# State-space stage of an eight-core kernel: squares of the step sizes on ScalarE, every product with C on VectorE, nothing on GpSimd

**Trace summary.** How to read it: one execution, slowest core, us unless ns; L and a number is a source line. 1 busy time by engine, 2 the same in 40 slices (tenths; PEclk the granted TensorE clock), 3 DMA queues, 4 the chain that set the end, 5 groups by cost and what they waited for, 6 DMA issues and landing times. The chain is left out here.

```text
span 1092.1 us, 12173 instructions; the slowest of 8 cores (1087.3 to 1092.1 us)
## 1 busy us (share of the span) xinstructions
PE 767.5 (70%) x4392; PEld 295.0 (27%) x4392; DVE 556.1 (51%) x999; ACT 500.0 (46%) x545; POOL 340.9 (31%) x324
## 2 busy tenths in 40 slices
PE   0526999679998999898128666656446652599897
PEld 0311342233233323233013211111033310144335
DVE  0400444274526443443654899999957152265123
ACT  0024759476885787785113754545303300244410
POOL 0012423342453336333110665646604420000001
PEclk9957989899999999899558877887667955699989
DMA  3611212200220122000220000000001423000000
GB/s 85 157 48 48 76 29 77 73 4 19 62 102 2 28 63 91 2 1 1 83 84 1 1 0 1 0 0 1 0 4 44 119 75 88 18 2 3 1 0 20
DMA packets 44468, 41.24 MB, mean 38 GB/s; under 512 B 18480, under 2 KB 37040, under 8 KB 43988
## 3 DMA queue, kind: packets, MB, share of 16 engines
q1 hardware_dynamic: 44392, 40.29, 12.7%
HBM read 33.01 MB, written 7.27 MB: 37 GB/s over the span
## 5 line engine op out<-in xcount | busy, mean ns | idle before, releaser
L1223 ACT ACTIVATE b_E<-b_psS,itau 128x1024 f32<-128x1024 f32 (+1 forms) x320 | 307.6, 1035 | 114.8 <-PE b_psS L1129 59.3
L1253 POOL TENSOR_TENSOR b_E<-b_E,visible 128x256 f32<-128x256 f32 (+1 forms) x160 | 151.6, 962 | 222.8 <-ACT b_E L1223 213.6
L1129 PE MATMUL b_psS<-b_Q,b_K 98*128 98x512 f16 (+3 forms) x768 | 176.2, 345 | 40.0 <-issue 18.7
L1149 PE MATMUL b_psO<-b_E,b_V 128*9 128x512 f32 (+3 forms) x1408 | 150.6, 503 | 9.1 <-POOL b_E L1253 9.0
L1817 POOL TENSOR_TENSOR p_sq<-p_u 128x1024 f32<-128x1024 f32 x32 | 97.2, 3045 | 79.5 <-DVE p_u L1841 79.5
L1861 DVE TENSOR_TENSOR_SCAN p_st<-p_st,p_sq 128x1024 f32<-128x1024 f32 x32 | 119.8, 3745 | 0.0
L1736 PE MATMUL p_psZ<-Bp,ident_bf 128*128 128x512 bf16 x192 | 68.4, 476 | 63.5 <-DVE p_u L1841 59.5
L1129 PEld LDWEIGHTS b_psS<-b_Q,b_K 98*128 98x128 f16 x768 | 62.8, 101 | 172.6 <-issue 72.2
L2446 ACT ACTIVATE ao_E<-ao_psS 128x1024 f32<-128x1024 f32 (+2 forms) x48 | 42.3, 882 | 117.6 <-PE ao_psS L2382 117.6
L2460 DVE TENSOR_REDUCE ao_mx<-ao_psM 128x1 f32<-128x512 f32 (+1 forms) x80 | 54.5, 691 | 74.7 <-PE ao_psM L2394 39.1
L1283 DVE COPY b_OT<-b_psO 128x512 f32<-128x512 f32 x32 | 22.0, 686 | 116.2 <-PE b_psO L1149 116.2
(11 more groups left out here) (262 smaller groups left out, 1110.3 us busy)
## 6 DMA issues: line engine op xcount, KB each, us to landing
b_Q<-q SPq DMA_DIRECT2D x36, 256.0 KB
x<-in_x SPq DMA_DIRECT2D x3, 1024.0 KB, 10.7
b_Q<-q SPq DMA_DIRECT2D x24, 128.0 KB
b_K<-k SPq DMA_DIRECT2D x36, 64.0 KB
q<-b_qp SPq DMA_DIRECT2D x16, 128.0 KB
k<-p_k_parts SPq DMA_DIRECT2D x4, 384.0 KB, 3.3
x<-k SPq DMA_DIRECT2D x3, 384.0 KB
v<-p_vx SPq DMA_DIRECT2D x2, 544.0 KB, 3.5
```

What stands on the lines that cost most here:

```text
L1129: last = pe.matmul(out[:, h, :], K[g][0:ROWS, 0, kt * P:(kt + 1) * P], Q[g][0:ROWS, h0 + h, qc * CH + q0:(qc + 1) * CH], start=True, stop= ...
L1149: last = pe.matmul(psO[s % 2][row:row + M, q0:CH], v[:, kt, 0, :], e[:, h, :], start=kt == 0, stop=kt == (qc + 1) * TPC - 1)
L1223: act.activation(view(E[t % E_RING], B_JOBS[t]), view(slot(("scores", t)), B_JOBS[t]), ACT.Exp, scale=c.itau[:, 2:3]).then_inc(e_ready, 1)
L1253: last = pool.tensor_tensor(e, e, c.visible[:, :].unsqueeze(1).broadcast_to([P, B_JOBS[t][2], P]), ALU.mult)
```

**Old kernel.**

| what | before |
|---|---|
| time, median of 3 runs | 1088.31 us (1087.88 to 1095.0) |
| profiled execution: span of the slowest core | 1092.1 us |
| spans of the 8 cores | 1087.3 to 1092.1 us |
| VectorE busy over the span | 556.1 us (51%) |
| ScalarE busy over the span | 500.0 us (46%) |
| GpSimd busy over the span | 340.9 us (31%) |
| TensorE busy over the span | 767.5 us (70%) |
| VectorE busy from 700 to 750 us, inside the stage | 49.97 of 50 us |

**Computes.**

```python
ssm_params = x @ Wx
B_ssm = ssm_params[..., :n]
C_ssm = ssm_params[..., n:2 * n]
delta_bias = ssm_params[..., 2 * n:]
gate = jax.nn.sigmoid(x @ Wg + bg)
delta = jax.nn.softplus(delta_bias[..., :, None] + B_ssm[..., None, :])

def step(hst, d_t):
    hst = jnp.exp(d_t * A) * hst + d_t * d_t
    return (hst, hst)
_, hs = jax.lax.scan(step, h0, d_seq)
y = jnp.einsum('blhn,bln->blh', hs, C_ssm)
yh = y[..., None] + xg * Dp[None, None, :, None]
y_full = yh.reshape(b, l, dm) * gate
return y_full @ Wo
```

**Modification.** The square of each head's step sizes, u*u, moves from GpSimd to ScalarE, which computes it with one ACTIVATE of the function Square, after the head's decays. It waits for the scan that read the same one of the two tiles of squares before. The product with C of every fourth head moves from GpSimd to VectorE, so that VectorE does all 32. GpSimd has no instruction left in the stage. The wait of the exps on the squares goes, as both now run on ScalarE, and TensorE waits for one semaphore of products instead of two.

```diff
@@ -1743,8 +1738,7 @@
-                    pe.wait_ge(prod_ok, b * (SH - SH // SHARE) + q + 1 - on_pool(q))
-                    pe.wait_ge(pool_prod_ok, b * (SH // SHARE) + on_pool(q))
+                    pe.wait_ge(prod_ok, b * SH + q + 1)
@@ -1772,7 +1766,6 @@
                 def exps(i, b, q):
-                    act.wait_ge(sq_ok, FREE + i - U_BACK[q] + 1)
                     act.wait_ge(z_ok, i + 1)
@@ -1785,9 +1778,13 @@
+                def squares(i, b, q):
+                    act.wait_ge(scan_ok, i + 1)
+                    act.activation(sq[q % RQ][:, :], u[U[q]][:, :], ACT.Square).then_inc(sq_ok, 1)
+
                 def batch(b, last):
                     for q in range(SH):
-                        for step, k in ((decays, 1), (logs, 3), (exps, 4)):
+                        for step, k in ((decays, 1), (squares, 1), (logs, 3), (exps, 4)):
@@ -1797,26 +1794,10 @@
                     if q == 1:
                         decays(0, 0, 0)
+                        squares(0, 0, 0)
                 exps(3, 0, 3)
...
-            @block.gpsimd
-            def _(pool):
-                pool.sem_inc(sq_ok, FREE)
-
-                def product(b, q):
-                    wait_alone(pool, scan_ok, RQ + b * SH + q + 1, tick)
-                    pool.tensor_tensor(st[U[q]][:, :], st[U[q]][:, :], m["CT"][:, ds(b * S, S)], ALU.mult).then_inc(pool_prod_ok, 1)
-
-                for b in range(OWN):
-                    for q in range(SH):
-                        i = b * SH + q
-                        pool.wait_ge(d_ok, FREE + i + 1)
-                        pool.wait_ge(scan_ok, i + 1)
-                        pool.tensor_tensor(sq[q % RQ][:, :], u[U[q]][:, :], u[U[q]][:, :], ALU.mult).then_inc(sq_ok, 1)
-                        if q % SHARE == 2:
-                            product(b, q - 1)
@@ -1857,16 +1838,15 @@
                         dve.wait_ge(a_ok, i + 1)
-                        dve.wait_ge(sq_ok, FREE + i + 1)
+                        dve.wait_ge(sq_ok, i + 1)
...
-                        if q % SHARE != 1:
-                            dve.wait_ge(scan_ok, RQ + i + 1)
-                            dve.tensor_tensor(st[U[q]][:, :], st[U[q]][:, :], m["CT"][:, ds(b * S, S)], ALU.mult).then_inc(prod_ok, 1)
+                        dve.wait_ge(scan_ok, RQ + i + 1)
+                        dve.tensor_tensor(st[U[q]][:, :], st[U[q]][:, :], m["CT"][:, ds(b * S, S)], ALU.mult).then_inc(prod_ok, 1)
```

More of the change, by code:

```diff
@@ L1685, in phase_ssm @@
     RQ = 2
-    SHARE = 4
-    def on_pool(q):
-        return (q + SHARE - 1) // SHARE
     def head_of(q):
@@ L1713, in phase_ssm @@
         z_ok, exp_ok, ln_ok, d_ok, sq_ok, a_ok = (c.sem("p5_" + n) for n in ("z_ok", "exp_ok", "ln_ok", "d_ok", "sq_ok", "a_ok"))
-        scan_ok, prod_ok, pool_prod_ok, read_ok, y_taken, skip_ok = (c.sem("p5_" + n) for n in ("scan_ok", "prod_ok", "pool_prod_ok", "read_ok", "y_taken", "skip_ok"))
+        scan_ok, prod_ok, read_ok, y_taken, skip_ok = (c.sem("p5_" + n) for n in ("scan_ok", "prod_ok", "read_ok", "y_taken", "skip_ok"))
         with nc.Block() as block:
```

**Predicted.** VectorE was taken to bound the state-space stage: 30 heads at 4.46 us, plus 2.7 gating, less 2.2, give 134.3 us instead of 179.3, 45 less, about 1 given back; 1045 us expected, between 1036 and 1062.

**After the run.** The kernel now needs 3.8% less time.

The changed kernel takes 1050.22 us (median of 5 runs, 1045.48 to 1052.28). The kernel before has a median of 1092.7 us over 5 runs, the three of the table and two more (1092.7 and 1106.86 us). The run of 1106.86 us fell into a slower state, which strikes any kernel now and then, and is left out of the ratio. The ratio is 0.9623 with a 95% interval of 0.9589 to 0.9657. On 1088.3 us that is 41 us less, between 37 and 45.

What follows compares the result with a forecast made beforehand.

Steps and rivals of the forecast that it cites:

- The main cause: State-space stage: GpSimd and VectorE get in each other's way; without GpSimd a scan costs VectorE about 2.21 us, not 3.98.
- two durations: VectorE's scans: 2.28 us for the first and last head beside an idle GpSimd, 3.98 for the second, 3.97 mid-stage.
- The sum: VectorE, 30 heads: 2.21 scan, 1.11 step sizes, 1.14 product, 4.46 us a head; 134.3 us instead of 179.3.
- two step sizes that the end lacks: VectorE at the stage's end: 2.2 us taken off the 30 heads' sum.
- The gating in the middle: VectorE in mid-stage: about 2.7 us added to the 30 heads' 133.8 us.
- The square that now stands in ScalarE's row ahead of the first scan: Head 0's square follows its decays on ScalarE, giving about 1 us of the gain back.
- 8 products of 1.14 us: VectorE takes on 8 products, at 1.14 us each, and the 30 heads still take 45 us less.
- four operations of 1 us: ScalarE per head: four operations of about 1 us, some 4.0 us, fit under VectorE's 4.46.
- A pair of table loads of 1283 ns a head: ScalarE: Square in another table than Exp and Ln; about 6.7 us a head, kernel about 1112 us; slower had chance 0.04.
- the bound: TensorE's 3.7 us a head at clock 0.81 fit; a lower clock would make it limit the stage, costing 10 to 20 us.

**Why the prediction was right.**

**The main cause.** The forecast was that GpSimd and VectorE get in each other's way, and that taking GpSimd out of the stage brings every scan back from 3.98 to 2.28 us. That is what happened: the scans' mean fell from 3745 to 2282 ns, 46.8 us over 32 heads, against 4.6 us more for the products. The forecast left open what they contend for; the runs show it. With GpSimd given an instruction per head that multiplies C by itself for nobody, the changed kernel lost its whole gain: 1097.5 us, scans of 3.97 us. With GpSimd writing zeros in the same places instead, it kept it: 1045.4 us, scans of 2.29 us. So it was neither a wait for the squares nor GpSimd being busy, but GpSimd reading SBUF while VectorE wants two inputs from there. The Trainium skill, "SBUF — State Buffer", section "Who interferes with whom", states it as an exclusive lock on a read interface that the two share, taken by whoever comes first, and lists a GpSimd instruction that only writes as harmless. All three points agree with these runs: scans of 3.97 us behind a reading GpSimd, scans of 2.29 us beside a writing one, and the first scan of the kernel before, which began 0.17 us ahead of a square on GpSimd, kept its 2.28 us, while the square took 3.81 us instead of 1.90.

**What the forecast misread.** It took the first scan's 2.28 us for a scan beside an idle GpSimd. GpSimd was at work; the scan had merely started before it. The forecast also spoke of two durations, for the ends and the middle, and the 32 scans have three: 3.97 or 3.98 us 22 times, 3.65 us 7 times, behind one of GpSimd's products, and 2.28 us 3 times, the third behind the gating in the middle. Neither changed the forecast, because 2.28 us is the undisturbed length all the same, and the 179.3 us of before were taken from the timeline as a whole.

**The sum.** Forecast were 4.46 us of VectorE a head and 134.3 us for the 30 heads from the second scan to the last; measured were 4.45 and 135.1, down from 179.3. The 0.8 us come from one term: 2.2 us were taken off for two step sizes that the end lacks, but only one of the two falls into these 30 heads, where the last interval is 3.46 us instead of 4.45, 1.0 us less. The gating in the middle, forecast at 2.7 us, took 2.64. The square that now stands in ScalarE's row ahead of the first scan was put at about 1 us. The first scan starts 2.06 us after the second step sizes instead of 1.14, so 0.9 us later, 0.84 of it idle until the square is done. The forecast time of 1045 us stands against 1050.2 measured; by the ratio of 0.9623 the gain is 41 us (37 to 45), and 43 had been forecast.

**Which part did it.** The forecast counted VectorE's extra work as 8 products of 1.14 us, which is right as busy time, but did not price the two parts apart. With the squares moved alone the kernel took 1047.7 us (0.9592 of before), with the products moved alone 1097.9 (1.0064). The squares are the whole gain. With the squares gone, a product on GpSimd saves VectorE 1.14 us and holds its next scan up by 3.65 - 2.28 = 1.37 us, which is a loss of 0.2 us a head, hidden once where VectorE did the gating meanwhile.

**ScalarE.** It was forecast to fit four operations of 1 us into a head. It does: the Square took 1042 ns, and ScalarE had 0.50 us left in each steady head. It was also needed. With the squares on VectorE instead the kernel took 1081.1 us, 30 heads 169.0 us. So of the 44 us that 30 heads gained, 10 came from silencing GpSimd with VectorE doing all of its work, and 34 from handing the squares on to ScalarE, which has time for them.

**The two risks.** A pair of table loads of 1283 ns a head, which would have made the kernel slower, did not come: the stage has one load, and Square runs between Exp and Ln without another. TensorE did not become the bound either. It was forecast to need 3.7 us a head at a granted clock of 0.81; from 650 to 700 us it took about 2.9 us of each 4.45 at 0.93 (32.19 of 50 us busy). Over the whole stage its granted clock rose from 0.78 to 0.87, while it was busy for 65% of the time instead of 59%, and ScalarE waited for the logits only 4.9 us in 32 heads.

**What to carry to other kernels.**

Look at the shortest and longest duration of one instruction of one shape. Where VectorE bounds a stage, its two-input instructions on SBUF have two lengths, and the long one goes with a GpSimd instruction that reads SBUF, price GpSimd's work at what it adds to VectorE, here 3.97 - 2.28 = 1.69 us for a square that VectorE itself does in 5.58 - 4.45 = 1.13. Give such work to ScalarE if it has the time, else even to VectorE; leave to GpSimd what only writes, or what runs while VectorE has at most one input in SBUF. A short duration alone does not show that GpSimd was idle: look at which of the two began first.

**What the runs showed of the hardware.**

- The wait goes both ways and hides in the busy time. A GpSimd product of 128x1024 f32 of a tile with itself took 1.90 us with VectorE out of its way and 2.81 us when VectorE's product had begun 0.15 us earlier. The scan behind it took 3.97 us, of which 1.83 passed until GpSimd was done. Both engines show as busy throughout, so VectorE at 49.97 of 50 us in the kernel before was not VectorE at work throughout: in a head of 6.14 us, 3.97 - 2.28 = 1.7 us were a wait.
- GpSimd's product of the states with C, two different inputs, took 2.36 us beside VectorE's step sizes, not 1.90. Whether the second input or the neighbour costs the 0.46 us, no run shows.
- VectorE's step sizes, with one input in SBUF and one in PSUM, took 1.19 us beside GpSimd's product in the kernel with the squares alone moved, and 1.19 us in the changed kernel, where GpSimd is idle.
- GpSimd memsets of 128x1024 f32, 0.95 us each and two a head, ran beside two-input VectorE instructions without any effect: 1.22 and 2.29 us.
- TensorE's eight f32 matmuls that sum two heads' products took 3.63 us at a granted clock of 0.50, the lower level of 1.2 GHz, and 1.91 us at 1.00, the upper one of 2.4 GHz, both in the kernel before. Ahead of the group of 3.63 us TensorE had been idle for 4.66 us; ahead of the group of 1.91 us it had been busy for 3.2 us without a gap (at a mean granted clock of 0.56). In the changed kernel's mid-stage they took 1.91 us at 1.00. No run isolated what the clock is worth here, as TensorE bounds neither kernel in this stage.
